# A chunked state-space scan with its convolution kept in PSUM, its mask moved into the decays and its skip term on TensorE

### What does this kernel compute?

```python
zxbcdt = jnp.einsum('bld,ed->ble', u, W_in)
z   = zxbcdt[..., :D_INNER]                       # 256
xBC = zxbcdt[..., D_INNER:D_INNER + CONV_DIM]     # 512
dt  = zxbcdt[..., D_INNER + CONV_DIM:]            # 4 heads
xBC = jax.nn.silu(_causal_depthwise_conv(xBC, conv_w, conv_b))   # 4 taps
x   = xBC[..., :D_INNER].reshape(Bsz, L, NHEADS, HEADDIM)        # 4 heads of 64
Bm  = xBC[..., D_INNER:D_INNER + D_STATE]
Cm  = xBC[..., D_INNER + D_STATE:]
dt  = jax.nn.softplus(dt + dt_bias[None, None, :])
A   = -jnp.exp(A_log)
# scan over tokens: h = h * exp(dt A) + (dt x) outer B;  y = h . C
y = _ssd_scan(dt, A, x, Bm, Cm)
y = y + D[None, None, :, None] * x
y = y.reshape(Bsz, L, D_INNER) * jax.nn.silu(z)
y = y * lax.rsqrt(jnp.mean(y * y, axis=-1, keepdims=True) + EPS) * norm_w[None, None, :]
return jnp.einsum('ble,de->bld', y, W_out)
```

### What was edited?

The last tap's product and the bias of the convolution are made by ScalarE inside PSUM, and VectorE's three other taps add to them there, the last one into `acc`; `pX` becomes two buffers, and `pre` keeps two chunks side by side, so that the copy of the history is made by ScalarE in odd chunks only. The causal mask is no longer a product on VectorE: a bf16 product of TensorE adds a large negative number to the masked log decays before the exponential, and the four matmuls of `pD` become one with 512 columns. dt and the state's weight lie side by side in `coef`, and GpSimd scales the token rows by both in one instruction. D x is added by TensorE into `pY` with two products of `xs` and a diagonal matrix `skip`, so `xD`, `y3` and their two GpSimd instructions fall away. The state is decayed and added to in one instruction of VectorE for each head, four for a unit, and `Hd` falls away. The turned output and its projection share `pO`. The front (token rows and scores) is made one unit ahead, and the order of stages in a step changes on TensorE, ScalarE and VectorE.

```diff
-        pre = sb("pre", [P, CONV_CHUNKS, NB, HIST + P])
+        pre = sb("pre", [P, CONV_CHUNKS, NB, HIST + 2 * P])
...
-        GT = sb("GT", [P, 2, P])
+        xB = sb("xB", [P, NB, D_INNER + D_STATE])
+        far = sb("far", [P, P], BF16)
         M = sb("M", [P, 2, SSM_HEADS, P])
-        xdt = sb("xdt", [P, 2, SSM_HEADS, HEADDIM])
-        xw = sb("xw", [P, 2, SSM_HEADS, HEADDIM])
-        xD = sb("xD", [P, 2, SSM_HEADS, HEADDIM])
+        xf = sb("xf", [P, 2, XS_FORMS, SSM_HEADS, HEADDIM])
+        xdt, xw = xf[:, :, 0], xf[:, :, 1]
+        skip = sb("skip", [P, 2, 2, HEADDIM])
...
-        pX = ps("pX", [P, NB, P])
-        pP = ps("pP", [P, 512])
+        pX = [ps(f"pX{i}", [P, NB, P]) for i in range(2)]
...
-        ITEMS_AHEAD, MA_AHEAD, DECAY_AHEAD = NB + 2, 2, 1
+        ITEMS_AHEAD, MA_AHEAD, DECAY_AHEAD, FRONT_AHEAD = NB + 3, 2, 1, 1
...
-                pe.wait_ge(pre_ready, index(item))
+                pe.wait_ge(conv_tap, less(index(item), 1) * HIST)
                 rhs = hT4[:, :, ds(n, 1), :].rearrange("p b c t -> p b (c t)")
-                nc.tensor.matmul(pX[:], sh.W_inT[:, W_CONV + m * P:W_CONV + (m + 1) * P], rhs,
+                nc.tensor.matmul(pX[m % 2][:], sh.W_inT[:, W_CONV + m * P:W_CONV + (m + 1) * P], rhs,
                                  start=True, stop=True).then_inc(xbc_psum, 1)
 
...
@@ -426,79 +422,92 @@
                 q, k = index(unit), unit[1] % 2
                 pe.wait_ge(ma_ready, q + 1)
                 pe.wait_ge(decay_ready, q)
-                for h in range(SSM_HEADS):
-                    t = nc.tensor.matmul(pD[:, h, :], ma[:, k, h, :], sh.le[:], start=True, stop=True)
-                t.then_inc(decay_psum, 1)
+                nc.tensor.matmul(pD[:], sh.gt[:], ma[:, k, :, :], start=True, stop=False)
+                nc.tensor.matmul(pD[:], sh.ident_bf[:], far[:].unsqueeze(1).broadcast_to([P, SSM_HEADS, P]), start=False,
+                                 stop=True).then_inc(decay_psum, 1)
 
             def back(unit):
                 n, b, s = unit
                 q, k = index(unit), b % 2
                 pe.wait_ge(m_ready, q + 1)
-                pe.wait_ge(xscaled, q * 3 + 1)
+                pe.wait_ge(xscaled, q + 1)
                 pe.wait_ge(y2_ready, q)
                 pe.wait_ge(h_ready, q + 1)
+                for m in range(2):
+                    nc.tensor.matmul(pY[:, 0, 2 * m:2 * m + 2, :], xs[s][:, m, b, :], skip[:, m, :, :], start=(m == 0), stop=False,
+                                     skip_group_check=True)
                 for h in range(SSM_HEADS):
-                    nc.tensor.matmul(pY[:, 0, h, :], M[:, k, h, :], xdt[:, k, h, :], start=True, stop=True)
-                nc.tensor.matmul(pY[:, 1, :, :], xs[s][:, 3, b, :], H[:, b, :, :], start=True,
-                                 stop=True).then_inc(y_psum, 1)
-                pe.wait_ge(xscaled, q * 3 + 2)
+                    nc.tensor.matmul(pY[:, 0, h, :], M[:, k, h, :], xdt[:, k, h, :], start=False, stop=False,
+                                     skip_group_check=True)
+                nc.tensor.matmul(pY[:, 1, :, :], xs[s][:, 3, b, :], H[:, b, :, :], start=False, stop=True,
+                                 skip_group_check=True).then_inc(y_psum, 1)
                 pe.wait_ge(h_ready, q + NB)
-                nc.tensor.matmul(pS[:, 0:D_INNER], xB[:, k, D_INNER:], xw[:, k, :, :], start=True,
+                nc.tensor.matmul(pS[:, 0:D_INNER], xB[:, b, D_INNER:], xw[:, k, :, :], start=True,
                                  stop=True).then_inc(state_psum, 1)
 
...
-            def out_transpose(unit):
-                q, k = index(unit), unit[1] % 2
-                pe.wait_ge(y4_ready, q + 1)
+            def outputs(unit):
+
...
                 pe.wait_ge(yT_ready, q)
-                for m in range(2):
...
+                if project:
+                    pe.wait_ge(proj_ready, less(q, 1))
+                if turn:
+                    pe.wait_ge(y4_ready, q + 1)
+                    for m in range(2):
+                        t = nc.tensor.transpose(pO[:, m * P:(m + 1) * P],
+                                                y4[:, k, 2 * m:2 * m + 2, :].rearrange("p h e -> p (h e)"),
+                                                sh.ident[:])
+                if project:
+                    for m in range(2):
+                        t = nc.tensor.matmul(pO[:, 2 * P:3 * P], yT[:, 1 - k, m * P:(m + 1) * P], Wn[:, m, :],
+                                             start=(m == 0), stop=(m == 1))
+                t.then_inc(out_psum, 1)
...
             def step(unit):
-                for stage, d in ((back, -BACK), (in_proj, ITEMS_AHEAD), (front, 0), (decays, DECAY_AHEAD),
-                                 (out_transpose, -TURNED), (out_proj, -PROJECTED)):
+                for stage, d in ((front, FRONT_AHEAD), (in_proj, ITEMS_AHEAD), (back, -BACK), (decays, DECAY_AHEAD)):
                     if exists(at(unit, d)):
                         stage(at(unit, d))
+                if exists(at(unit, -TURNED)) or exists(at(unit, -PROJECTED)):
+                    outputs(unit)
...
         def _(act):
             def pre_copy(item):
-                j, m = index(item), item[1]
+                j, m, odd = index(item), item[1], item[2]
                 act.wait_ge(xbc_psum, j + 1)
-                act.wait_ge(hist_ready, j + 1)
-                nc.scalar.copy(pre[:, m, :, HIST:], pX[:]).then_inc(pre_ready, 1)
+                act.wait_ge(conv_tap, less(j, CONV_CHUNKS - 1) * HIST)
+                if odd:
+                    act.wait_ge(hist_clear, 1)
+                    nc.scalar.copy(pre[:, m, :, 0:HIST], pX[m % 2][:, :, P - HIST:])
+                nc.scalar.copy(pre[:, m, :, HIST + odd * P:HIST + (odd + 1) * P], pX[m % 2][:]).then_inc(pre_ready, 1)
+                act.wait_ge(pre_ready, j + 1)
+                nc.scalar.activation(pX[m % 2][:], pX[m % 2][:], ACT.Identity, scale=sh.conv_w[:, m, TAPS - 1:],
+                                     bias=sh.conv_b[:, m:m + 1]).then_inc(first_tap, 1)
...
 
             def out_proj(unit):
                 n, b, _ = unit
-                act.wait_ge(proj_psum, index(unit) + 1)
-                nc.scalar.copy(proj4[:, b, ds(n, 1), :].rearrange("p a d -> p (a d)"), pP[:, 0:D]).then_inc(proj_ready, 1)
+                act.wait_ge(out_psum, index(unit) + 2)
+                nc.scalar.copy(proj4[:, b, ds(n, 1), :].rearrange("p a d -> p (a d)"), pO[:, 2 * P:3 * P]).then_inc(proj_ready, 1)
...
             def step(unit):
                 n, b, s = unit
-                for stage, d in ((pre_copy, ITEMS_AHEAD), (tokens_first, 0), (decays, DECAY_AHEAD),
+                for stage, d in ((tokens_first, FRONT_AHEAD), (pre_copy, ITEMS_AHEAD), (decays, DECAY_AHEAD),
                                  (out_transpose, -TURNED), (squares, -TURNED), (out_proj, -PROJECTED)):
                     if exists(at(unit, d)):
                         stage(at(unit, d))
-                if b == 2 and known(n, 0, CHUNKS - 1):
+                if b == 1 and known(n, 0, CHUNKS - 1):
                     silu(n + 1, 1 - s)
...
             for j in range(ITEMS_AHEAD):
-                pre_copy((j // NB, j % NB, 0))
-            silu(0, 0)
+                if j == CONV_CHUNKS:
+                    silu(0, 0)
+                pre_copy((j // NB, j % NB, j // NB % 2))
...
             def tap(k):
                 def stage(item):
 
-                    j, m = index(item), item[1]
-                    src = pre[:, m, :, HIST - k:HIST - k + P]
-                    w = sh.conv_w[:, m, TAPS - 1 - k:TAPS - k]
-                    if k == 0:
+                    j, m, odd = index(item), item[1], item[2]
+                    first = HIST - k + odd * P
+                    src = pre[:, m, :, first:first + P]
+                    if k == 1:
                         dve.wait_ge(pre_ready, j + 1)
+                        dve.wait_ge(first_tap, j + 1)
+                    else:
+                        dve.wait_ge(conv_tap, j * HIST + k - 1)
+                    out = pX[m % 2][:]
+                    if k == HIST:
                         dve.wait_ge(xs_ready, less(j, CONV_CHUNKS - 1))
-                        op = nc.vector.tensor_scalar(acc[:, m, :, :], src, w, sh.conv_b[:, m:m + 1], ALU.mult, ALU.add)
-                    else:
-                        dve.wait_ge(conv_tap, j * TAPS + k)
-                        op = nc.vector.scalar_tensor_tensor(acc[:, m, :, :], src, w, acc[:, m, :, :], ALU.mult, ALU.add)
-                    op.then_inc(conv_tap, 1)
+                        out = acc[:, m, :, :]
+                    nc.vector.scalar_tensor_tensor(out, src, sh.conv_w[:, m, TAPS - 1 - k:TAPS - k], pX[m % 2][:], ALU.mult,
+                                                   ALU.add).then_inc(conv_tap, 1)
                 return stage
...
-
-            def decayed_state(unit):
-                n, b, _ = unit
-                q, k = index(unit), b % 2
```

(140 more changed lines are left out.)

12 lines of the change are left out of this document (2 added, 10 removed).

### Where does the old version spend its time?

The page is one execution under the profiler, slowest core; times in us unless marked ns, Lnnn a source line. Parts: engine busy times, 40 slices in busy tenths (PEclk is TensorE's granted clock), DMA queues, the critical chain, the costliest instruction groups (busy, mean ns, idle before and its releaser), DMA issues. The chain is left out here.

```text
span 1440.9 us, 34846 instructions
## 1 busy us (share of the span) xinstructions
PE 1157.6 (80%) x9904; PEld 828.7 (58%) x9905; DVE 1050.5 (73%) x2300; ACT 837.8 (58%) x1983; POOL 636.4 (44%) x726
## 2 busy tenths in 40 slices
PE   4668777857699999555699898999999676999992
PEld 3356666745599999332233333333333556999991
DVE  4499988766566666576999898998991365666666
ACT  4454554443366666344188787877889433666661
POOL 0067777841477777310322212222222214777771
PEclk9688998877799999766599999999999887999996
DMA  4000000007011111295111212112110170111116
GB/s 111 0 1 2 0 0 1 1 30 248 13 48 51 51 49 51 65 277 189 25 25 34 41 26 48 25 34 40 26 26 3 34 245 13 50 51 51 49 51 187
DMA packets 80995, 81.92 MB, mean 57 GB/s; under 512 B 15890, under 2 KB 65682, under 8 KB 80886
## 3 DMA queue, kind: packets, MB, share of 16 engines
q1 hardware_dynamic: 64790, 55.35, 13.8%
q0 software_dynamic: 10240, 21.52, 5.1%
q10 hardware_dynamic: 5856, 3.67, 0.8%
HBM read 51.20 MB, written 29.23 MB: 56 GB/s over the span
## 5 line engine op out<-in xcount | busy, mean ns | idle before, releaser
L2103 DVE TENSOR_REDUCE ag_cand<-ag_pM 128x8 f32<-128x1024 f32 (+2 forms) x288 | 339.1, 1221 | 39.7 <-PE ag_pM L1922 19.9
L2059 ACT ACTIVATE ag_Pt<-ag_pS 128x512 f32<-128x512 f32 x576 | 309.6, 600 | 82.9 <-PE ag_pS L1948 76.6
L1948 PE MATMUL ag_pS<-a_q,a_k 51*128 51x512 bf16 (+3 forms) x768 | 188.4, 337 | 10.4 <-issue 9.3
L1922 PE MATMUL ag_pM<-a_k,a_q 48*128 48x128 bf16 (+3 forms) x1152 | 174.1, 291 | 21.9 <-DVE ag_cand L2103 10.6
L1988 PE MATMUL ag_pO<-ag_Pt,a_vg 128*32 128x256 f32 (+2 forms) x2304 | 180.9, 397 | 0.4 <-POOL ag_Pt L1877 0.4
L1877 POOL TENSOR_SCALAR_AFFINE_SELECT ag_Pt<-ag_Pt 128x512 f32<-128x512 f32 (+1 forms) x96 | 75.6, 789 | 230.8 <-ACT ag_Pt L2059 229.6
L710 POOL DMA_INDIRECT f_xg<-h_rows,f_source x152 | 147.5, 971 | 58.9 <-issue 36.5
L1948 PEld LDWEIGHTS ag_pS<-a_q,a_k 51*128 51x128 bf16 x768 | 56.7, 95 | 138.9 <-ACT ag_Pt L2059 113.2
L1376 DVE SCALAR_TENSOR_TENSOR f2e_act_r<-f2e_pA,f2e_w,f2e_gl 128x128 f32<-128x128 f32 x228 | 66.0, 345 | 37.5 <-ACT f2e_gl L1330 37.4
L1922 PEld LDWEIGHTS ag_pM<-a_k,a_q 48*128 48x128 bf16 x1152 | 65.2, 98 | 45.2 <-DVE ag_cand L2103 29.2
L1376 DVE SCALAR_TENSOR_TENSOR f1e_act_r<-f1e_pA,f1e_w,f1e_gl 128x128 f32<-128x128 f32 x228 | 66.0, 345 | 33.4 <-ACT f1e_gl L1330 33.4
(11 more groups left out here) (347 smaller groups left out, 2782.2 us busy)
## 6 DMA issues: line engine op xcount, KB each, us to landing
f_W<-in_We SPq DMA_DIRECT2D x8, 1152.0 KB, 10.8
qk_parts<-aq_part SPq DMA_DIRECT2D x14, 384.0 KB, 3.2
a_q<-qk_parts SPq DMA_DIRECT2D x28, 192.0 KB, 3.7
a_k<-qk_parts SPq DMA_DIRECT2D x28, 192.0 KB, 4.4
f_We<-in_We SPq DMA_DIRECT2D x8, 576.0 KB, 11.6
all_big<-results SPq DMA_DIRECT2D x16, 256.0 KB, 3.2
f2e_back<-results SPq DMA_DIRECT2D x16, 256.0 KB, 5.5
qk_parts<-aq_part SPq DMA_DIRECT2D x14, 256.0 KB, 3.5
```

What stands on the lines that cost most here:

```text
L1922: t = nc.tensor.matmul(pM[p][:, r, at * P:(at + count) * P], q[s][rows, j, qt * P:(qt + 1) * P], k[s][rows, j, first * P:(first + count) * ...
L1948: return nc.tensor.matmul(out[:, at * P:at * P + n], k[s][lanes, j, kt * P:(kt + 1) * P], q[s][lanes, j, tiles.start * P:tiles.stop * P], ...
L2059: nc.scalar.activation(Pt[u % UNIT_SLOTS][:, r, :], pS[slot][:], ACT.Exp, scale=SCALE).then_inc(s_taken, 1)
L2103: nc.vector.tensor_reduce(out, src, AX, ALU.max).then_inc(m_taken, 1)
```

### What were the times without the change?

| | before |
|---|---|
| median of 3 runs | 1445.29 us (1442.61 to 1447.86) |
| the profiled execution | 1442.66 us, span in the trace 1440.9 us |
| PE busy / PEld busy | 1157.6 us (80%) / 828.7 us (58%) |
| DVE busy | 1050.5 us (73%) |
| ACT busy | 837.8 us (58%) |
| POOL busy | 636.4 us (44%) |
| granted TensorE clock, mean of the span | 0.884 |

### What did the forecast say?

The prediction took TensorE to bound the scan after the change, at 6.3 us a step instead of 7.2. Saving 0.9 us in each of 32 steps, about 29 us, gave 1416 us, between 1397 and 1436.

### What happened to the run time?

Change in run time: -3.8%.

The kernel after takes 1390.47 us (median of 4 runs, 1389.27 to 1393.25), the kernel before 1445.62 us in the same comparison; the ratio is 0.9623, with a 95% interval of 0.9598 to 0.9647.

What follows compares the result with a forecast made beforehand.

Steps and rivals of the forecast that it cites:

- VectorE sets the pace before: In the scan before the change, VectorE was taken as the limit: busy 38.90 of 40 us, TensorE 28.70 us.
- A step of 7.2 us before: One unit of the scan before was taken to last about 7.2 us: VectorE working 7.0, TensorE 5.2.
- VectorE falls to 5.3 us a step: In the scan, VectorE's remaining taps, scores product, additions and four state updates were summed to about 5.3 us.
- ScalarE stays below both: In the scan, ScalarE gains a pass over PSUM yet was to stay less busy than VectorE and TensorE.
- TensorE becomes the limit: In the scan after, TensorE was to set the step, its work growing from 5.2 to about 6.0 us.
- At 6.0 us a step, and 6.3 with clock and stalls: TensorE's scan step after: about 6.0 us at full clock, taken as 6.3 us with lower clock and some stalls.
- 0.3 us more for clock and stalls: Addition to TensorE's 6.0 us scan step for time below full clock and stalls where SiLU and table loads hold ScalarE.
- added products at a clock of about 0.8: Rival in the scan: TensorE needs about 7.5 us a step, kernel near 1455 us; chance of slower 0.08.
- the forecast's ground, that a busier TensorE holds more of the full clock: In the scan, a busier TensorE was to hold more of the full clock than the earlier stretch at 0.83.
- 32 steps times 0.9 us: The saving over the scan: 0.9 us in each of 32 steps, about 29 us.
- The reordering hides the waits: In the scan, fronts and second buffers a unit ahead should hide waits for the scores product; no separate size given.
- Start and drain hardly move: The parts before and after the scan's steps were to take about as long as before.

### Why was the prediction right in direction and too small?

The main cause of the 55 us: VectorE set the step of the scan before, and the change took so much work off it that TensorE sets the step now, at 5.35 us, without a gap and at full clock. Over the 31 steps between the first and the last unit the mean went from 6.92 us to 5.06, which gives 57.6 us; the drain after them takes 3.8 back. That TensorE is the limit now is shown by doubling one of its costs: with the two skip products issued twice (and halved) the kernel took 1402.69 us, 12.2 more, and a unit of the scan 0.40 us more.

- **VectorE sets the pace before: right, in the main.** With one of four taps left out, the kernel before took 18.4 us less. In the 26 steps that hold taps, 0.74 of that tap's 0.92 us came off each; waits between engines held the rest.
- **A step of 7.2 us before: right.** The 26 steps with taps took 7.36 us each, and six at full clock, from 160.75 to 203.40 us, 7.11. The mean of 6.92 is lower because the last five, without taps, took 4.6.
- **VectorE falls to 5.3 us a step: too high.** The terms (three taps, the scores product, two additions, four state updates) make 5.4, and they measured 4.6: taps of 0.74 to 0.75 us for 0.92, and 0.85 us for the four updates for 1.1. Its busy time is lower still, as their durations overlap: 61.52 us of the 80 from 120 to 200 us, which are 15 steps of 5.35, so 4.1 us a step. A tap was slow because both its inputs lay in SBUF beside a busy GpSimd: with the taps accumulated in SBUF again, and the same counts, they took 0.944 us and GpSimd's scaling 1.352 instead of 1.040 us, while with GpSimd idle, at the start of the kernel before, such taps took 0.78 us. The Trainium skill, "SBUF — State Buffer", section "Who interferes with whom", says that a VectorE instruction with two SBUF inputs contends with a GpSimd instruction that reads SBUF, and one with at most one SBUF input, outside its 2-port modes, does not; the kernels with the taps in PSUM and in SBUF agree with it. This error cost the forecast nothing, as VectorE wasn't the limit: the scan with taps in SBUF ended at 249.8 us against 249.4.
- **ScalarE stays below both: not so, and without effect.** It is busy 64.84 of the same 80 us, a little more than VectorE, and below TensorE's 80.00.
- **TensorE becomes the limit: right. At 6.0 us a step, and 6.3 with clock and stalls: the step that failed.** It is 5.35 us; base, additions and stalls were each priced too high. The base, 5.2 us of TensorE's work a step before, was busy time in 40 us divided by 5.5 units, a count from VectorE's records; on TensorE the same 40 us held the work of 5.8 units (191 matmul records at 33 a unit). In the timeline before, the work from 160.75 to 165.10 us, and 0.45 us for its last group (what that group occupies after), make 4.80. The additions were priced at durations, 0.61 and about 0.25 us, less 0.04, which is 0.8; from start to start the two occupy 0.45 and 0.21 us, and with what the merged decay product saves, the step grew by 0.55, from 4.80 to 5.35. Matmul durations overlap, and only starts add up. The Trainium skill, "Perfetto Trace Analysis", section "Identifying the Most-Contended Engine", holds matmul busy share a poor measure of the distance to the roofline because the instructions are pipelined; here the overlap is seen in the 0.61 us that occupy 0.45.
- **0.3 us more for clock and stalls: did not come.** From 115 to 195 us TensorE is busy all 80 us at a granted clock of 1.00, the 2.4 GHz level, where it had 0.83 to 1.00 in the stretches of 40 us from 120 to 240 us before. So the way to a slower kernel, added products at a clock of about 0.8, did not come either. Before, TensorE paused for the scores product in every step (1.92 us ahead of 167.63 us); in this stretch it never pauses. That the pauses are what lowered the clock before is not shown: from 160 to 200 us it paused in every step too, and had 1.00. Nor did the forecast's ground, that a busier TensorE holds more of the full clock, stand in the two stretches it was read from: 28.70 us busy of 40 at 1.00, and 31.67 at 0.83.
- **32 steps times 0.9 us: 0.9 should have been 2.0 in a full step** (7.36 less 5.35), and 1.86 on the mean of all, with the shorter steps at both ends.
- **The reordering hides the waits: true, but small.** With fronts in their own unit's step again the kernel took 1394.19 us, 3.7 us more, and its scan ended 3.3 us later.
- **Start and drain hardly move: the start didn't, the drain grew by 3.8 us.**

What the skip term on TensorE does by itself: with it moved back to GpSimd the scan ended 9.7 us earlier, at 239.7 us, yet the kernel took 1389.99 us, since attention, a later layer whose code is the same, took 409.0 us instead of 399.1. On TensorE the term lies on the path of the scan and costs it that time; the gain of the change is in its other parts, which were not taken apart further.

### What carries over to other kernels?

When the limit moves to TensorE, price its step by the distance from start to start in a dense stretch, not by durations or by busy time over a rough count of units, and ask what in the new step would still bring the stalls and the lower clock seen before, ahead of adding them: the 0.3 us added here did not come. Where GpSimd works on SBUF at the same time, an elementwise operand in PSUM instead of SBUF can shorten the instructions of both engines (taps from 0.944 to 0.750 us, GpSimd's scaling from 1.352 to 1.040); it shows in the kernel's time only if one of them sets the step, which was not so here. Judge a change of one stage by that stage's own start and end as well as by the kernel's time: a later stage can take back what was gained.

### What was not expected of the hardware?

- The same attention code, from its first scores product to its last, took 399.1 us in the kernels before and after, and 409.0 and 409.3 us in the two kernels whose scan ended 10 us earlier, those without the skip products on TensorE. In the other four it took 396.6 us (skip products twice, 675.0 to 1071.6 us), 398.1 us (fronts in the unit's own step), 398.5 us (one tap left out before) and 402.4 us (taps in SBUF). In three stretches of the kernel with the skip term on GpSimd the granted clock was 0.87 to 0.91 where the kernel after has 0.91 to 0.96. Its data were the same, so they are not the reason; what is, stays open.
- GpSimd's scaling lost more than VectorE's taps where both read SBUF: 1.352 us for 1.040 us of work, beside taps of 0.944 us for 0.750 us. Its product for the decays lost less, 1.128 us for 1.039.
